# Mask before row maximum on VectorE, an addition inside the threshold search, a shorter branch for ties and another order at the end of a graph kernel

### What is the reference?

```python
def _adj_from_feats(Xa, W1, W2, W3):
    logits = (Xa @ W1) @ W2 @ (Xa @ W3).T
    # nucleus: per row keep the largest softmax values until their sum reaches 0.9
    masked = jnp.where(keep, logits, -jnp.inf)
    return jax.nn.softmax(masked, axis=1)
S = S + I;  Rf = S / rowsum(S);  Rb = S / colsum(S)[:, None]
for s in range(2):
    A = _adj_from_feats(Xa, W1, W2, W3)
    Xf = Rf @ Xf;  Xb = Rb @ Xb;  Xa = A @ Xa
    Z = Z + (Xf @ U1[s] + Xb @ U2[s] + Xa @ U3[s])
Y = X + Z
return (Y - mean(Y)) / sqrt(var(Y) + eps) * gamma + beta      # added to x
```

### Which lines change?

On VectorE in step 1: the order of an iteration becomes flags, `add_z`, mask, row maximum, search, and `read_acc` runs between the two halves of the search. The loop ends one iteration earlier; the last tile's `read_acc` is done after the first four groups are finished, then its `add_z`, then the last group. ACT takes one evaluation ahead of the exponential and does the sums and the normalisation of all but the last tile ahead of the last tile's copies. The branch for extra ties keeps the flag in its register instead of loading it again, and steps from round to round with one compare and branch each. The arithmetic is otherwise the same; the last tile's two additions swap their order.

```diff
--- before.py
+++ after.py
@@ -1055,7 +1055,10 @@
                 sign_sum(1, i, u)
 
             def sum_rows(a):
-                act.wait_ge(acc_read, NT + a + 1)
+                if a < NT - 1:
+                    act.wait_ge(acc_read, NT + a + 1)
+                else:
+                    act.wait_ge(z_read, NT)
                 wait(act, y_summed, a)
                 nc.scalar.activation(y_junk[:, 0, :], hy[:, a, :], ACT.Copy, scale=-1.0 / D, accum_out=mean[:, a:a + 1], saturate=False).then_inc(y_summed, 1)
 
@@ -1114,16 +1117,23 @@
             for j in range(4):
                 copy_pt(NT, j)
             exponentials(1, 5)
-            for n in range(5, NT + 8):
+            for n in range(5, NT + 4):
                 a = n - 4
+                if n == NT + 2:
+                    last_norm(n)
+                if n == NT + 3:
+                    last_norm(n)
+                    last_norm(n + 1)
+                    sum_squares(NT - 2)
+                    normalize(3)
                 if live(n - 1):
                     evaluate(0, n - 1)
                 if live(n - 2):
                     evaluate(2, n - 2)
+                if live(n - 1):
+                    relu_sum(1, 1, n - 1)
                 if n > 5 and live(n):
                     exponentials(1, n)
-                if live(n - 1):
-                    relu_sum(1, 1, n - 1)
                 if live(a):
                     copy_pt(NT + a, 0)
                     copy_pt(NT + a, 1)
@@ -1132,7 +1142,11 @@
                 if live(a):
                     copy_pt(NT + a, 2)
                     copy_pt(NT + a, 3)
-                last_norm(n)
+                if n < NT + 2:
+                    last_norm(n)
+            sum_rows(NT - 1)
+            sum_squares(NT - 1)
+            normalize(4)
 
         @block.vector
         def _(dve):
@@ -1254,7 +1268,7 @@
                     yield h, V.scalar_tensor_tensor(win[:, :], part, threshold, part, op, ALU.mult,
                                                     accum_out=sc[:, sums + h:sums + h + 1])
 
-            def search_window(k, rounds, seq, segment_count=None):
+            def search_window(k, rounds, seq, segment_count=None, between=None):
 
 
 
@@ -1264,6 +1278,8 @@
                     for i in range(NSEG // 2):
                         last = V.max(cand[:, h * NSEG // 2 + i, :], win[:, i * P:(i + 1) * P])
                     seq.step(last)
+                    if between and h == 0:
+                        between()
                 seq.mark(V.tensor_scalar(col(12), col(10), col(11), -1.0, ALU.add, ALU.mult))
                 seq.mark(V.tensor_scalar(target[:, k:k + 1], full[:, k, 1:2], P_NUC, None, ALU.mult))
                 segments = V.tensor_reduce(found[:, k, 2:3], cand[:, :, 7:8].rearrange("p s a -> p (s a)"), AX_X, ALU.max)
@@ -1375,14 +1391,14 @@
                 row = trp[0][0:1, 0:P] if s and a else ms[0:1, D:D + P]
                 V.tensor_reduce(worst[0:1, k:k + 1], row, AX_X, ALU.max).then_inc(flag_read, 1)
 
-            before_mend = {}
+            before_mend, flag_of = {}, {}
 
             def mask(s, a):
                 k, ga = a % NK, NT * s + a
                 always = ALWAYS_CUT[s]
                 dve.wait_ge(flag_read, ga + 1)
                 flagged = V.value_load(worst[0:1, k:k + 1], min_val=0, max_val=2 * BAD)
-                before_mend[s, a] = nc.cur_bb
+                before_mend[s, a], flag_of[s, a] = nc.cur_bb, flagged
                 dve.br_cmp(flagged, 8 * always + 1, on_true=f"mend_{s}_{a}", on_false=f"keep_{s}_{a}", comp_op="IS_GE")
                 nc.switch_bb(f"keep_{s}_{a}")
                 if always:
@@ -1396,17 +1412,16 @@
 
                 k, always = a % NK, ALWAYS_CUT[s]
                 nc.switch_bb(f"mend_{s}_{a}", parent=before_mend[s, a])
-                mended = nc.cur_bb
-                flagged = V.value_load(worst[0:1, k:k + 1], min_val=0, max_val=2 * BAD)
-                dve.br_cmp(flagged, IS_BAD, on_true=f"retry_{s}_{a}", on_false=f"cut_{s}_{a}", comp_op="IS_GE")
-                nc.switch_bb(f"cut_{s}_{a}")
+                mended, flagged = nc.cur_bb, flag_of[s, a]
+                dve.br_cmp(flagged, IS_BAD, on_true=f"retry_{s}_{a}", on_false=f"cut_{s}_{a}_{always}", comp_op="IS_GE")
                 for i in range(always, max(ROUNDS)):
-                    with ExitStack() as more:
-                        if i > always:
-                            more.enter_context(dve.If(flagged >= 8 * i + 1))
-                        for ins in cut_ties(s, k, i, i + 1):
-                            drained(ins)
-                dve.br(f"keep_{s}_{a}")
+                    nc.switch_bb(f"cut_{s}_{a}_{i}")
+                    for ins in cut_ties(s, k, i, i + 1):
+                        drained(ins)
+                    if i + 1 < max(ROUNDS):
+                        dve.br_cmp(flagged, 8 * i + 9, on_true=f"cut_{s}_{a}_{i + 1}", on_false=f"keep_{s}_{a}", comp_op="IS_GE")
+                    else:
+                        dve.br(f"keep_{s}_{a}")
                 nc.switch_bb(f"retry_{s}_{a}", parent=mended)
                 if s == 0:
                     drained(V.memset(lo[:, k, :], 0.0))
@@ -1438,19 +1453,22 @@
                     V.tensor_tensor(y, acc[:, D:2 * D], y, ALU.add).then_inc(acc_read, 1)
                 else:
                     y = hy[:, u, :]
-                    dve.wait_ge(z_read, u + 1)
+                    dve.wait_ge(z_read, min(u + 1, NT - 1))
                     seq.step(V.scalar_tensor_tensor(y, acc[:, 0:D], d_f[:, u:u + 1], y, ALU.mult, ALU.add))
                     V.scalar_tensor_tensor(y, acc[:, D:2 * D], d_b[:, u:u + 1], y, ALU.mult, ALU.add).then_inc(acc_read, 1)
 
             def add_z(a):
                 dve.wait_ge(ax_done, 4 * (NT + a) + 4)
-                dve.wait_ge(z_added, NT)
+                if a < NT - 1:
+                    dve.wait_ge(z_added, NT)
+                else:
+                    dve.wait_ge(acc_read, 2 * NT)
                 V.scalar_tensor_tensor(hy[:, a, :], ms[:, 0:D], p_inv[:, a % NK:a % NK + 1], hy[:, a, :],
                                        ALU.mult, ALU.add).then_inc(z_read, 1)
 
-            def search(s, b):
+            def search(s, b, between=None):
                 dve.wait_ge(window_set, NT * s + b + 1)
-                search_window(b % NK, ROUNDS[s], seq, NT * s + b + 1).then_inc(found_set, 1)
+                search_window(b % NK, ROUNDS[s], seq, NT * s + b + 1, between).then_inc(found_set, 1)
 
             for t in range(NT):
                 read_projection(t)
@@ -1509,24 +1527,25 @@
             search(1, 2)
             add_z(0)
             mask(1, 1)
-            for n in range(5, NT + 5):
+            for n in range(5, NT + 4):
                 if n > 5:
                     if live(n - 4):
                         read_flags(1, n - 4)
+                    add_z(n - 5)
+                    if live(n - 4):
+                        mask(1, n - 4)
                     if live(n):
                         row_maximum(1, n)
-                    if live(n - 4):
-                        mask(1, n - 4)
-                    add_z(n - 5)
-                read_acc(1, n - 5)
                 if live(n - 2):
-                    search(1, n - 2)
+                    search(1, n - 2, lambda: read_acc(1, n - 5))
+                else:
+                    read_acc(1, n - 5)
                 if n == NT + 2:
                     finish(0)
-                if n == NT + 3:
-                    finish(1)
-                    finish(2)
-            finish(3)
+            for n in (1, 2, 3):
+                finish(n)
+            read_acc(1, NT - 1)
+            add_z(NT - 1)
             finish(4)
             last_block = nc.cur_bb
             dve.br("all_done")
```

### What did one profiled run look like?

One profiled execution on the slowest core, in us unless ns is written; L12 is line 12 of the kernel. 1 busy time (PEld: TensorE's weight loads), 2 busy tenths in 40 slices (PEclk: granted clock), 3 DMA queues, 4 the chain that ended last, 5 costly groups with the idle time before them and its releaser, 6 DMA issues. The chain is left out here.

```text
span 969.0 us, 14152 instructions
## 1 busy us (share of the span) xinstructions
PE 823.4 (85%) x4326; PEld 690.6 (71%) x4326; DVE 753.5 (78%) x1966; ACT 551.7 (57%) x745; POOL 537.6 (55%) x1391
## 2 busy tenths in 40 slices
PE   0896999999998989989968498979969897959993
PEld 0775888778887778779867476858758775748773
DVE  6668899989998898424556779989798998879753
ACT  2365567666676664337765476757747774843104
POOL 3015554556545652135887658885858886755101
PEclk9987999999999999979989799998979998979997
DMA  5039667776676744000000242120222220722301
GB/s 182 1 127 284 197 185 219 206 227 208 196 218 195 242 149 109 1 1 1 1 1 1 94 168 88 61 114 1 88 88 88 87 87 5 269 88 84 113 22 44
DMA packets 25299, 109.98 MB, mean 113 GB/s; under 512 B 2944, under 2 KB 10880, under 8 KB 19072
## 3 DMA queue, kind: packets, MB, share of 16 engines
q1 hardware_dynamic: 22912, 92.23, 26.3%
q0 software_dynamic: 2304, 16.78, 8.9%
HBM read 73.35 MB, written 35.65 MB: 112 GB/s over the span
## 5 line engine op out<-in xcount | busy, mean ns | idle before, releaser
L1003 ACT COPY pt<-trp 128x512 f32<-128x512 f32 x128 | 72.3, 588 | 238.9 <-PE trp L774 178.4
L983 ACT ACTIVATE junk<-e,tr 128x2048 fp8e4<-128x2048 f32 x64 | 128.1, 2001 | 30.1 <-POOL tr L309 27.6
L788 PE MATMUL ms<-xa,pt 128*128 128x256 f32 x512 | 126.1, 397 | 5.4 <-ACT pt L1003 5.4
L991 ACT ACTIVATE junk<-e,tr 128x2048 fp8e4<-128x2048 f32 x64 | 128.3, 2005 | 3.5
L788 PE MATMUL ms<-hy,pt 128*128 128x256 f32 x512 | 115.9, 379 | 0.8 <-ACT pt L1003 0.8
L788 PEld LDWEIGHTS ms<-xa,pt 128*128 128x128 f32 x512 | 98.1, 199 | 21.6 <-issue 9.2
L774 PE MATMUL trp<-ident,e 128*128 128x128 f32 x512 | 73.5, 284 | 43.7 <-DVE p_inv L1393 42.3
L1265 DVE MAX8 cand<-win 128x8 f32<-128x128 f32 x512 | 105.3, 279 | 2.2
L788 PEld LDWEIGHTS ms<-hy,pt 128*128 128x128 f32 x512 | 94.8, 190 | 13.4 <-issue 1.2
L774 PEld LDWEIGHTS trp<-ident,e 128*128 128x128 f32 x512 | 63.0, 146 | 56.6 <-DVE p_inv L1393 47.2
L1254 DVE SCALAR_TENSOR_TENSOR win<-e,tr 128x1024 f32<-128x1024 f32 x64 | 82.8, 1294 | 18.1 <-POOL tr L309 16.3
(11 more groups left out here) (228 smaller groups left out, 2093.1 us busy)
## 6 DMA issues: line engine op xcount, KB each, us to landing
s_rows<-in_adj_dram SPq DMA_DIRECT2D x16, 1024.0 KB, 8.6
st_store<-st_hi SPq DMA_DIRECT2D x32, 512.0 KB, 3.2
st_store<-st_lo SPq DMA_DIRECT2D x32, 512.0 KB, 4.1
colacc<-in_adj_dram POOLq DMA_DIRECT2D x16, 1024.0 KB, 11.1
st_even<-st_store SPq DMA_DIRECT2D x8, 2048.0 KB, 7.7
st_odd<-st_store SPq DMA_DIRECT2D x8, 2048.0 KB, 7.9
x_in<-in_x_dram SPq DMA_DIRECT2D x2, 1024.0 KB, 7.1
x_again<-in_x_dram SPq DMA_DIRECT2D x1, 2048.0 KB, 11.2
```

Of the source, the lines that this page charges most:

```text
L788: last = nc.tensor.matmul(ms[:, 0:D], pt[:, j % 2, b, :], rhs[:, i, :], start=(i == 0), stop=(i == NT - 1))
L983: nc.scalar.activation(junk[:, :], e[:, k, :], ACT.Relu, bias=tr[:, k, 0:1], scale=-1.0, accum_out=gs[:, k, 0:1], saturate=False).then_inc ...
L991: nc.scalar.activation(junk[:, :], e[:, k, :], ACT.Sign, bias=tr[:, k, 0:1], scale=-1.0, accum_out=gs[:, k, 1:2], saturate=False).then_inc ...
L1003: nc.scalar.copy(pt[:, j % 2, :, :], trp[j % 2][:, :]).then_inc(pt_copied, 1)
```

### How long did it take before?

| | before |
|---|---|
| median of 3 runs | 970.31 us (967.66 to 971.87) |
| profiled execution | 972.43 us, span in the trace 969.0 us |
| mean granted clock of TensorE | 0.944 of full |
| busy: PE / PE weight load / VectorE / ACT / GpSimd | 823.4 / 690.6 / 753.5 / 551.7 / 537.6 us |
| tie removal L1370 on `e` | 36 times, 2276 ns each (32 belong to the regular masks) |
| row maximum L1243 | 32 times, 2280 ns each |
| exponential L977 | 32 times, 1977 ns each |
| TensorE transpose L774 | 512 times, 284 ns each |

### Faster or slower?

The kernel now needs 1.8% more time.

The changed kernel takes 988.62 us (median, 986.77 to 990.37) against 969.51 us (967.66 to 971.87): a ratio of 1.0179, 95% interval 1.0156 to 1.0201. (The ratios in this document are those on record with each measurement; they differ from the quotient of the two medians, here 1.0197, by up to 0.2%.) The change makes the kernel about 1.8% slower, and no run of one kernel reaches the times of the other; 973 us had been predicted, with a range up to 984.

The account below looks back on a forecast made before the run. VectorE was taken to set the pace in step 1's second half, about 23.4 us of its own work per tile. Terms: 970.3 + 9 (loop) - 1 (branch) - 5.4 (end) = 973 us, range 963 to 984.

Parts of the forecast that it names:

- the branch for extra ties: Extra cuts, entered four times: about 1.2 us saved each, three entries lose the row maximum's cover; together about -1 us.
- The cause of the loss: ACT takes the exponential before the masked tile's copies, which come about 4.3 us after the mask instead of about 1.2.
- the late copies: Step 1 loop: roughly 3 us delay passes into copies, products, next flags and next threshold; counted within net +0.9 us.
- net +0.9 us a tile: Step 1 loop, second half: net slowdown per tile from the new order, +9 us over ten tiles.
- lost cover: VectorE: the flag's register load no longer hides under the row maximum, put at 0.8 us a tile.
- the addition in the search: VectorE, inside the search: gives back 0.4 us of waits for TensorE.
- the ring: Mask, copies, products, next flags in step 1: takes up the late copies' delay; loop total +9 us over ten tiles.
- The end: After TensorE is done: about 1.0 us of acc additions and 1.5 us of normalisation leave the chain; -5.4 us.
- The prediction's rival: VectorE's queue absorbs the later copies, only shorter end and branch show: 963 us; chance of faster 0.32.

### Why was the prediction wrong?

It forecast 973 us against 988.6 measured. The changed kernel is slower since ACT's copies of each masked tile now stand behind an exponential that waits for the late row maximum: with the copies alone put back ahead of it, the kernel takes 970.4 us. The prediction named this cause, but its term for it, half a microsecond a tile, was about a quarter of what it costs. It also had the branch for extra ties with the wrong sign. Point by point:

**The cause of the loss was named.** The prediction said that ACT's exponential would stand between the mask and the copies of the masked tile, since it waits for a row maximum that now follows the mask, and that the copies would come 4.3 us after the mask in place of 1.2. Measured are 4.2 us behind each of the ten masks that a row maximum follows (in one the mask is over at 835.40 and the copy begins at 839.63), against 0.8 to 1.6 us in the kernel before. That this is the main cause is shown by exchanging two steps on ACT alone: with the copies ahead of the exponential and all the rest of the change kept, the kernel takes 970.4 instead of 988.6 us. The old kernel with the mask put first and nothing else changed has one more evaluation ahead of the copies, which come 6.3 us after the mask, and takes 1008.6 us. TensorE's wait for the copies goes 3.3, 26.1, 44.5 us through these three kernels.

**The step that failed: the late copies in "net +0.9 us a tile".** The 0.9 us are 0.8 us of lost cover (the register load of the flag, which the row maximum used to hide), less 0.4 us for the addition in the search, plus what the 3 us of late copies cost: 0.5 us a tile are left for that. The runs show about 2.1. Tiles without extra ties are 24.2 us apart from mask to mask in the kernel before, 26.2 after, and 24.1 with the copies back ahead of the exponential and all else of the change kept. The lost cover was sized about right (reading the flags to mask takes such a tile 8.7 us after, and 10.0 us before with the 2.3 us of the row maximum in it) and costs nothing on balance, as the 24.1 us show. So the late copies carry the whole growth of these tiles. All ten distances grew by 26.4 us in sum (8.4 of it in the one with a slow branch passage, below), where +9 had been taken for the ring and -1 for the branch. What the term left out (idle times from the two traces):

- Mask, copies, products and the flags for the next mask form a ring, and in four of the ten tiles it had next to no slack to take the delay. In the kernel before, TensorE's flag product of these tiles was over between 0 and 0.8 us before VectorE read the flags (in one, the two products begin at 825.73 us and VectorE reads at 826.62). After, VectorE waits 1.8 to 2.9 us for the flags in these four, and their distances grew by 2.1 to 2.9 us.
- The other six had 2.3 to 5.1 us of slack for the flags, but there the delay comes in by a second ring that the same copies feed. ACT's evaluations follow the copies, and the search follows the last threshold: in these six it waited 0.7 to 1.9 us before, and waits 2.3 to 3.0 us after. Over all ten tiles VectorE waits 9.5 us more for flags and 7.7 us more for thresholds.
- TensorE's wait is paid twice in part of the tiles. In one wait of 3.8 us for the copies the granted clock was 0.51 (the 1.2 GHz level), and 0.55 while the next eight products took 3.51 us; with the clock at full eight such products take 1.97 us. That tile's branch lets TensorE stand idle too, and in the kernel before its eight products took 2.55 us. Of the six tiles without extra ties two have it (3.38 and 2.95 us after waits of 3.8 and 2.35 us, where the kernel before has 1.97), and four do not (1.97 us after waits of 1.7). The busy time of these products between 590 and 880 us is 85.7 us, and 79.7 us with the copies ahead.

GpSimd is also held up beside a mask, but that is not what grew. A threshold instruction of 0.34 us took 2.40 us from 858.43 on, while VectorE's multiply of the mask ran from 858.27 to 860.62. That agrees with the Trainium skill, "SBUF — State Buffer", section "Who interferes with whom": a VectorE instruction with two SBUF inputs contends with a GpSimd instruction that reads SBUF, since the port pair that they share is an exclusive lock. But in the kernel before nine of the ten masks have a GpSimd instruction stretched so, to between 1.7 and 2.5 us, and after only six have one, so this does not explain the growth.

**"The addition in the search gives back 0.4 us" failed too.** With the row maximum first, the kernel that has the addition inside the search, the early evaluation and the early `add_z` is 0.7% slower than the one without the three. The waits of these additions went away, but they were 2.1 us in ten tiles before and not 4, and longer waits for thresholds came (24.2 against 11.8 us between 560 and 960 us). Which of the three carries it was not tried.

**The end was right.** The prediction took 5.4 us off; the end is 6.4 us shorter in the two traces, and the kernel before with the new end alone ran at 0.9930 of before, which is 6.8 us less. Reading off which operations no longer stand behind TensorE's last product was enough.

**The branch was wrong in sign.** The prediction took about 1.2 us saved at each of four entries and a lost cover at three. With the new end and branch in the old order of the loop three of the four passages, from reading the flags to the mask's end, are indeed about 1 us shorter. The first is 6.9 us longer (22.6 against 15.7 us), so that end and branch together ran at 0.9974 where the end alone ran at 0.9930. In that passage VectorE halts 2.2 us inside the branch and 6.2 us on the way back. Holding back the 2 MB load of S that ran then took 3.6 us off the passage (19.0 us), and the kernel from 0.9974 to 0.9914. So about half of the passage's extra time is the load. The other half remains with no load running, in two halts of 1.9 and 2.9 us, in place of none and 0.4 us in the second passage. The Trainium skill, "Runtime: NRT & Kernel Launch", section "Instruction fetch mechanics", says that instructions come in blocks of 16 KiB through a window of two, and that a taken branch out of the window must fetch first. The traces agree so far: every kernel with the new branch shows 51 packets of instructions and every kernel with the old one 48, and with the load held back one of them arrives in each of the two halts, at 642.0 and 647.2 us. The packets hold about 8 KB each (0.39 MB in 48), so the size of a block is not shown. That the new code crosses a block's border just there, and so loses the block to return to, is inferred and not shown. No run moved the code.

**The sum.** The copies behind the exponential cost 18.5 us (1.0179 less 0.9988 of 970 us), the branch about 4, and the end gives about 6.8 back. That makes 16 of the 17.4 us that the ratio stands for, and leaves about 1 for the rest of the loop, inside the spread of the runs. The prediction's rival, that the ring would cost nothing and the kernel take 963 us, was wrong outright: even with the copies ahead again it takes 970.4, for the branch costs where it was to gain.

### What carries over to other kernels?

When an operation is moved on one engine, walk the program of each engine that waits for it: an engine that takes its list in order, as ACT does here, and meets the moved result early in its list holds back everything behind it, even work for which the inputs are ready, as the copies were. Here two steps exchanged on ACT were worth 18 us of 989. Before discounting a delay in a ring, compare the arrival of each input with the moment of its use, in every tile and for every input that hangs on the late result: in four tiles of ten the flags came as they were needed and a delay of 3 us passed nearly in full, and in the other six it came in by the thresholds. A shorter branch is to be timed in place: its saving of 1 us in each of three passages was lost to a fourth in which VectorE stood still, in part while a load ran and in part, it seems, for its instructions.

### What did the runs show of the hardware?

- VectorE came back from a branch in 0.4 us where no halt was seen; the same code, in another passage, took 2.9 us to come back with no load running and instruction packets arriving, and 6.2 us while a 2 MB load filled the DMA engines.
- GpSimd's instruction on one element per partition took 2.40 us in place of 0.34 while VectorE's multiply of two SBUF operands ran (858.27 to 860.62 us). Nine of ten masks had an instruction stretched so in the kernel before, and six of ten in the changed one.
- TensorE's granted clock was 0.51 in a wait of 3.8 us and 0.55 in the 3.5 us of products after it, then 1.00; after waits of 1.7 us the eight products took 1.97 us.
